# Batch 1's neighbour codes: all sixteen summed in PSUM and copied by ScalarE, with a new order string

## The diff under test

`by_scalar` now holds for all 16 codes of batch 1, not only for the 8 with `ch == 1`. For such a code TensorE adds `VR` itself to the PSUM bank, with one more 512-column matmul, and ScalarE copies the sum out; VectorE has no part in it. `by_scalar` also decides which semaphore the scatter and the next user of the bank wait for. The string `ORDER` is another one as well, over its whole length: it has the same letters in the same numbers per strand, but the sequence of steps on each engine differs from the first steps on.

```diff
 ORDER = (
-    "nAAWDAnAnDXDDDADUADDUUUMDDAAWDDADUDTRBDMMBUATDUUUUMWADAADgBBMBBMMBMBRksNUsMsNsMNUUUSsDSSUSsDssMUssDsS"
...
-    "OEtOOYpQttqOtQqOttQtOtjYtpQtqtEOqjqEqpqqiqqiYii"
+    "nXADDUAUWnAADDDDDDMDnDAATMUADBDAMUABDDWABRTMDDDDWMBBBMgBMMBRsUUkAsMNssSAMNhsAUSNsAMSDSUSssDssSADssDs"
...
+    "QtOOQtOOtYGtQtOqtQtttttYjqqOYEpjqEqqfYqYqiiYiiY"
 )
...
         def by_scalar(b, k, ch):

-            return b == 1 and ch == 1
+            return b == 1
```

More of the change, by code:

```diff
@@ L49 @@
 ORDER = (
[L50 to L53, removed]
-    "OEtOOYpQttqOtQqOttQtOtjYtpQtqtEOqjqEqpqqiqqiYii"
+    "nXADDUAUWnAADDDDDDMDnDAATMUADBDAMUABDDWABRTMDDDDWMBBBMgBMMBRsUUkAsMNssSAMNhsAUSNsAMSDSUSssDssSADssDs"
+    "sSDRMSUsDUDDsADWDDTDBDUlBMDBMDDgTDDFFBFdMdFMBRBkdBBmFmFmeNFsHdmFsUmNdedNdKsmtUmUVvemKdmdKKvdKeeSmdvd"
+    "tUmmKKoethsUssKLsQtsstsLsstsstsKtJsQttpJtJtZlSpQZZQtdtQdZSttmddLttLdZLtJmZmtSmtHpKmdemStedtZLmpSKQmt"
+    "dtKQdJttZdSSEQOtLmKdEKemKVvQKtmKeKKQKetvtftOtQpOtqQvqtdtotEqEtemQQtppQtQJtOOqOtQLQttOJpQJJYtJEpttQOE"
+    "QtOOQtOOtYGtQtOqtQtttttYjqqOYEpjqEqqfYqYqiiYiiY"
 )
```

## The computation

```python
# layer 0
h = jnp.maximum(_layernorm(x, axis=-1), 0.0)
x = x + jnp.matmul(adj / jnp.clip(adj.sum(2, keepdims=True), 1.0, None), h)
# layer 1
h = jnp.maximum(_layernorm(x, axis=-1), 0.0)
neigh = (adj_ > 0) & ~eye
rank = jnp.cumsum(ni, axis=-1) - ni
rem = neigh & (sk > 1) & (rank % sk == sk - 1) & mask[:, :, None]
rem = rem | jnp.swapaxes(rem, 1, 2)
nd = jnp.where(rem, 0.0, adj_) > 0
s = jnp.sort(jnp.where(nd[..., None], h[:, None, :, :], jnp.inf), axis=2)
agg = ...          # quantiles 0.25, 0.5, 0.75 of s with weights 0.25, 0.5, 0.25
x = x + (relu((h + agg) @ W1 + b1) @ W2 + b2) * mask[..., None]
```

## The kernel as it stood

| | before |
|---|---|
| time, median of 3 (lowest to highest) | 222.17 us (221.7 to 224.27) |
| the profiled execution's own time | 220.97 us |
| its span, slowest core | 219.1 us |
| VectorE busy | 171.9 us (78%) |
| TensorE matmul busy | 170.5 us (78%) |
| ScalarE busy | 114.7 us (52%) |
| GpSimd busy | 56.4 us (26%) |
| codes by VectorE (24) | 16.2 us, 686 ns each |
| codes copied by ScalarE (8) | 569 to 597 ns each |

### One profiled run, no edit

One profiled execution on the slowest core, in us unless ns is written; L12 is line 12 of the kernel. 1 busy time (PEld: TensorE's weight loads), 2 busy tenths in 40 slices (PEclk: granted clock), 3 DMA queues, 4 the chain that ended last, 5 costly groups with the idle time before them and its releaser, 6 DMA issues. The chain is left out here.

```text
span 219.1 us, 5048 instructions; the slowest of 8 cores (215.0 to 219.1 us)
## 1 busy us (share of the span) xinstructions
PE 170.5 (78%) x1981; PEld 136.5 (62%) x1981; DVE 171.9 (78%) x462; ACT 114.7 (52%) x225; POOL 56.4 (26%) x83
## 2 busy tenths in 40 slices
PE   0089999999697989997876769899985847971941
PEld 0047889985486979777443569888654635841631
DVE  1676359867461799999899998999999999936970
ACT  2146868103688966857593457378764342303200
POOL 0001016344440093002078201000604000570063
PEclk9999999999999999999999957999999675555755
DMA  4999982025139410001034487000000000000000
GB/s 123 281 331 327 329 262 74 3 81 225 75 118 303 130 52 3 0 4 62 2 123 187 145 220 242 3 6 0 21 0 3 0 3 1 13 26 6 0 18 24
DMA packets 10111, 20.96 MB, mean 96 GB/s; under 512 B 1891, under 2 KB 4579, under 8 KB 10084
## 3 DMA queue, kind: packets, MB, share of 16 engines
q1 hardware_dynamic: 7716, 14.59, 21.9%
q0 software_dynamic: 1792, 5.90, 6.9%
q10 hardware_dynamic: 576, 0.12, 0.3%
HBM read 14.71 MB, written 5.90 MB: 94 GB/s over the span
## 5 line engine op out<-in xcount | busy, mean ns | idle before, releaser
L824 PE MATMUL psG<-AT,HL 128*64 128x256 f16 (+5 forms) x768 | 39.6, 257 | 2.8 <-ACT WORK L1088 1.5
L824 PEld LDWEIGHTS psG<-AT,HL 128*64 128x64 f16 x768 | 35.4, 110 | 5.1 <-issue 2.8
L707 PE MATMUL psT<-UM,NEIT 128*128 128x512 f16 (+3 forms) x128 | 22.8, 328 | 13.6 <-DVE NEIT L1277 11.9
L694 PE MATMUL psL<-H0A,AT 128*128 128x65 f32 x256 | 30.2, 274 | 0.0
L694 PEld LDWEIGHTS psL<-H0A,AT 128*128 128x128 f32 x256 | 29.7, 192 | 0.3
L1666 POOL DMA_INDIRECT out<-FR x16 | 15.7, 982 | 52.3 <-DVE FR L1447 48.6
L1343 DVE TENSOR_SCALAR AT<-POS 128x1024 f16<-128x1024 f16 (+9 forms) x50 | 25.2, 552 | 3.8 <-ACT POS L1027 2.7
L707 PEld LDWEIGHTS psT<-UM,NEIT 128*128 128x128 f16 x128 | 12.7, 108 | 22.6 <-issue 14.4
L1637 POOL DMA_INDIRECT rows<-VR,IDX x16 | 17.5, 1094 | 17.5 <-DVE VR L1314 12.6
L1314 DVE TENSOR_TENSOR VR<-psG,VR 128x512 f16<-128x512 f32 x24 | 16.2, 686 | 6.3 <-PE psG L747 4.7
L1027 ACT ACTIVATE POS<-psT 128x512 f16<-128x512 f16 x32 | 17.0, 605 | 6.2 <-PE psT L757 6.2
(11 more groups left out here) (153 smaller groups left out, 319.4 us busy)
## 6 DMA issues: line engine op xcount, KB each, us to landing
AT<-in_adjt SPq DMA_DIRECT2D x16, 512.0 KB, 12.2
RR<-rows SPq DMA_DIRECT2D x16, 256.0 KB, 4.2
FR<-rows SPq DMA_DIRECT2D x2, 528.0 KB, 6.4
X<-in_x SPq DMA_DIRECT2D x1, 512.0 KB, 5.6
rows<-VR,IDX POOLq DMA_INDIRECT x16, 3.3
out<-FR POOLq DMA_INDIRECT x16
CH<-in_ch SPq DMA_DIRECT2D x1, 128.0 KB, 13.9
CI<-in_ci SPq DMA_DIRECT2D x1, 96.0 KB
```

Source lines behind the costliest of these rows:

```text
L694: m = e.matmul(ps["L"][:, 65 * t:65 * t + 65], AT[:, slot(n), kk, t * P:t * P + P], H0A[:, T * b + 2 * kp + kk, :], start=(kp == kk == t = ...
L707: m = e.matmul(o[:, kk * P:COLS], half(t // 4)[:, at:at + P], UM[:, 0:COLS - kk * P], start=(kk == 0), stop=(kk == 3), skip_group_check=True)
L824: m = e.matmul(o[C * g:C * g + C, at:at + cols], HL[:, hl, b, k, :], OHB[:, n % 2, c0:c0 + cols], start=(k == 0 and hl == 0), stop=(k == T ...
```

## Timing with the edit

Slower: a run takes 2.5% more time than it did.

The changed kernel took 229.14 us (median of 6 executions, 228.0 to 233.97) against 222.75 us before (6 executions, 221.7 to 224.27). The ratio is 1.025, with a 95% interval of 1.014 to 1.036: the kernel is slower, and whether by more than 2% is not settled.

The account below looks back on a forecast made before the run. The prediction took VectorE to bound the kernel where the change acts. It summed -5.5 us of codes and +1.8 us for waits for gathers to -3.7 us: 222.2 to 218.5 us, range 213.5 to 223.0 us.

Parts of the forecast that it names:

- the new string at zero: Over the whole kernel, the new order string was counted as 0 us, since the profile rows don't price it.
- 5.5 us off the fullest engine: On VectorE, 8 codes of 0.684 us each leave, saving 5.5 us, of which 3.7 us was to reach the end.
- 1 to 2 us were taken off: From 140 to 160 us, TensorE at 19.41 of 20: VectorE's gain partly lost in waits for gathers, 1 to 2 us.
- Codes would no longer queue behind sorts: On VectorE, batch 1's codes no longer wait behind sorts, which should bring its scatters a little forward; no size given.
- ScalarE and TensorE had about the room: From 100 to 120 us, ScalarE (13.4 of 20 busy) takes 4.8 us more, TensorE (15.6) 1.7 us; both about fit.
- The rival: ScalarE, full from 106 to 121 us, delays gathers' copies and scatters by 4.8 us: about 227 us; slower by over 2%: 0.11.

Follow-up runs that it names:

- the new head and the old tail: Changed kernel with the new order string up to batch 1's last code and the old kernel's sequence for the steps left: 223.25 us against 222.45 us before.

## Looking back

### Why the prediction was wrong

- **The main cause of the outcome is the new order string, in its part behind batch 1's last code.** With that part put back to the old sequence, and all else of the change kept, the kernel took 223.25 us (222.15 to 224.97) in place of 229.2 us, about the 222.45 us of the kernel before beside it. On cores 4 to 7 alone the median span fell from 219.3 to 213.8 us, where the kernel before had 215.2 us. The new string alone, without the move, took 230.42 us against 224.22 us. The prediction left the new string at zero in its sum because no row priced it. That was its costliest step: a term that can't be priced isn't zero, and it should at least have widened the range upward. What that part costs is seen as VectorE's idle time behind 118 us, 15.3 against 10.9 us on core 6 at equal work. Within it, batch 1's coefficients (the weights of its last products, made by a chain through ScalarE, TensorE and GpSimd) come 7 us later; that they set the end there is likely and not shown.
- **5.5 us off the fullest engine were to bring 3.7 us.** VectorE did lose the work (171.9 to 166.9 us busy), but no gain reached the end. With the old order kept and only the eight codes moved, the kernel became slower, 228.29 against 224.22 us (ratio 1.021, interval 1.008 to 1.034). The traces read so: VectorE's other work in that stretch, much of it batch 0's, could wait; the end hangs on batch 1's chain from codes through scatters, loads and gathers, and a later code came out as a later end (on core 2 of that kernel 3.9 us at the last code, 4.8 us in the span). The Trainium skill, "Perfetto Trace Analysis", section "Identifying the Most-Contended Engine", says to optimise the engine with the highest occupancy first; by that rule VectorE was the right one (78% of the span). The runs with the move show what it cost instead, and the measurement decides.
- **1 to 2 us were taken off for waits for gathers from 140 to 160 us.** There were hardly any: VectorE was busy for 19.93 of these 20 us on core 6 in the changed kernel and for 19.86 us with the move alone, as before (19.90 us). The term was small, and its reason did not occur.
- **Codes would no longer queue behind sorts, so scatters would come forward.** In the old order they came later: the last code at 122.2 us in place of 119.3 us on core 6. Two engines had emptied the two PSUM banks, each in its own order. Left to ScalarE alone, one copy made it stand 1.96 us for TensorE's sum, and a gather's copy and a 3.6 us pass behind it slid by 1.7 us; that such waits make up the whole loss is not shown. In the changed kernel the last code does come forward, to 116.4 us, but by the new order and not by the move: with the new order and the old division of the codes it is at 116.2 us.
- **ScalarE and TensorE had about the room.** For TensorE that was nearly right: it priced the added matmuls at 1.7 us and let them cost nothing, and with all eight of them but VectorE doing the copies the kernel took 223.79 against 222.45 us (ratio 1.004, interval 1.000 to 1.008). ScalarE's 4.8 us did fit in busy time, too (15.6 of the 20 us from 100 to 120 on core 6 of the changed kernel), but room in busy time did not make them free: with the copies on ScalarE the old order cost 4 us, without them 1.3 us.
- **The rival** (the new order, with ScalarE holding gathers and scatters back, about 227 us) had the side, nearly the size, and half of the mechanism. In the old order ScalarE's copies go with later codes and gathers; in the new order they cost nothing (230.4 us without, 229.2 us with them), ScalarE was not full from 106 to 121 us (10.6 of 15 us on core 6, 12.9 on the slowest core), and the loss lies behind the codes, which it did not name.

### What to carry to other kernels

Where in-order engines run interleaved strands, an engine's busy share can tell little of what an operation on it is worth: here 5 us less on the fullest one brought no time. Follow the strand that ends last and ask what each moved operation makes its new engine wait for, and what stands behind it there. And when a change alters an operation and the schedule together, price them apart: here each alone cost 4 and 6 us, both together 5 to 6, and both with the old sequence behind the last code 0.8 us.

### What was not expected of the hardware

In this kernel GpSimd work beside VectorE was not free even where nothing waited for it. Eight adds of 128x256 f16 on a tile of their own, put behind the adds that finish batch 1's coefficients, took the kernel with the new head and the old tail from 223.25 to 227.74 us (the kernels before beside them were 222.45 and 222.23 us), and the median span of cores 4 to 7 from 213.8 to 216.6 us. On core 6 VectorE's busy time behind 118 us rose from 84.4 to 86.9 us, with the same operations. TensorE's granted clock was a little lower there, 0.75 against 0.78, which may have a part in the rest. The stretch and the timeline of the kernel with the eight adds:

```profile
118.00:230.00 112.00, 74.43 (x865) 60.45 (x865) 86.89 (x258) 42.41 (x106) 29.23 (x34) 0.75 0.13 35
```

```profile
168.81 7.61 POOL L1665 TENSOR_TENSOR IDLE<-IDLE 128x256 f16<-128x256 f16 x8
...
173.75 1.33 DVE L1415 TENSOR_TENSOR AT<-AT 128x736 f32<-128x736 f32 x1
...
180.01 0.92 DVE L1415 TENSOR_TENSOR AT<-AT 128x736 f32<-128x736 f32 x1
```

The first of VectorE's two ran while GpSimd was adding, the second when it was not. The Trainium skill, "SBUF — State Buffer", section "SBUF: two separate sides", says that a VectorE operation with two SBUF inputs and a GpSimd operation that reads SBUF exclude each other on a shared pair of ports, for the whole instruction. The 0.92 and 1.33 us agree with the two contending; that one is shut out for a whole instruction is not seen here, as the operation was lengthened by 0.4 us, and GpSimd's adds took 0.61 to 1.32 us each.
